# Another order of VectorE's side work in the 128-wide self-attention of a six-stage kernel

### What does this kernel compute?

```python
def _L1_attn_ref(x, Wqkv, bqkv, Wout, bout):
    H, Dh = (16, 128)
    qkv = x @ Wqkv + bqkv
    qkv = qkv.reshape(b, s, 3, H, Dh).transpose(2, 0, 3, 1, 4)
    q, k, v = (qkv[0], qkv[1], qkv[2])
    scores = jnp.einsum('bhqd,bhkd->bhqk', q, k) * scale
    scores = jnp.where(causal[None, None, :, :], scores, NEG)
    weights = jax.nn.softmax(scores, axis=-1)
    out = jnp.einsum('bhqk,bhkd->bhqd', weights, v)
    out = out.transpose(0, 2, 1, 3).reshape(b, s, H * Dh)
    return out @ Wout + bout
...
x = x + _L1_attn_ref(_layernorm(x, axis=-1), ...)
...
# the last block; its table lookup w = lut[idx] is done ahead, in the fourth stage
def _ghost_linear(x, idx, lut):
    w = lut[idx]
    return jnp.einsum('bsh,oh->bso', x, w)
```

### What was edited?

VectorE's list: in the long step both halves of a lookup's terms are made, the first ahead of the pack's low part and the second behind it, then the queries, then both halves of the value weights' low part. In step 1 of four the first half of the next lookup's terms stands ahead of the pack's low part, in step 3 its second half; step 2 has none. Before, each step had one half of the terms at its end, and steps 1 and 2 each had a half of the value weights. The layer norm's statistics go from step 3 to step 2 of a group, and the last of the four normalisations from step 12 to step 13. ScalarE's list: the cast of a pack goes ahead of the four copies of values, and both halves of the value weights' cast go into the long step. SyncE's list: loads of indices, value weights and inputs and the stores of found rows are placed to fit, and the wait for the last group's store goes from the group's start to step 2.

```diff
@@ SyncE, group(g, last) @@
-                sp.wait_ge(stored, g * 16 + 16)
-                sp.dma_start(y[:, :, :], x_g[g]).then_inc(xres_in, 16)
-                if not last:
-                    sp.wait_ge(xn_ready, g + 1)
-                    sp.dma_start(x[:, :, :], x_g[g + 1]).then_inc(x_in_s, 16)
                 for h in range(HEADS):
+                    if h % GB == 3 and not (last and h == HEADS - 1):
+                        load_indices(s0 + (h // 2 + 1))
                     if not (last and h + 3 > HEADS + 1):
                         sp.wait_ge(w_ready, n0 + (h + 3))
                         load_pack(h + 3)
-                    if h % GB == 2 and not (last and h // GB + 2 >= QUADS):
+                    if h % GB == 0:
+                        load_indices(s0 + (h // 2 + 1))
+                    if h == 2:
+                        sp.wait_ge(stored, g * 16 + 16)
+                        sp.dma_start(y[:, :, :], x_g[g]).then_inc(xres_in, 16)
+                    if h == 0 and not last:
+                        sp.wait_ge(xn_ready, g + 1)
+                        sp.dma_start(x[:, :, :], x_g[g + 1]).then_inc(x_in_s, 16)
+                    if h % GB == 1 and not (last and h // GB + 2 >= QUADS):
                         sp.wait_ge(wv_ready, g * QUADS + (h // GB + 2))
                         load_quad(h // GB + 2)
-                    if h % 2 == 1:
-                        if h > 1:
-                            store_found(s0 + (h // 2 - 1))
-                        if not (last and h == HEADS - 1):
-                            load_indices(s0 + (h // 2 + 1))
+                    if h % GB == 1 and h > 1:
+                        store_found(s0 + (h // 2 - 1))
+                    if h % GB == 3:
+                        store_found(s0 + (h // 2 - 1))
@@ VectorE, ahead of the groups and group(g, last) @@
             dve.wait_ge(table_in, 16)
+            make_terms(0, 0)
+            low_pack(2, 2)
+            make_terms(0, 1)
...
                 n0 = g * HEADS
+                lookups = g * (HEADS // 2)
                 for h in range(HEADS):
+                    crowded = h % GB == 0
                     if h > 0:
                         row_max(n0 + h, h)
                         o_low_part(n0 + (h - 1), h - 1)
                         invert_sums(n0 + h)
-                    if made_in(("Q", h + 1), last):
+                        if not crowded and made_in(("Q", h + 1), last):
+                            q_out(n0 + (h + 1), h + 1)
+                        if crowded:
+                            make_terms(lookups + h // 2, 0)
+                        if h % GB == 1:
+                            make_terms(lookups + (h // 2 + 1), 0)
+                        if h % GB == 3:
+                            make_terms(lookups + h // 2, 1)
+                        low_pack(n0 + (h + 2), h + 2)
+                        if crowded:
+                            make_terms(lookups + h // 2, 1)
+                    if crowded:
                         q_out(n0 + (h + 1), h + 1)
-                    low_pack(n0 + (h + 2), h + 2)
-                    if h % GB in (1, 2) and not (last and h // GB == QUADS - 1):
-                        low_quad(g * QUADS + (h // GB + 1), h % GB - 1)
+                        if not (last and h // GB == QUADS - 1):
+                            low_quad(g * QUADS + (h // GB + 1), 0)
+                            low_quad(g * QUADS + (h // GB + 1), 1)
                     if h == HEADS - 2 and not last:
                         low_xnT(g + 1)
-                    if h == 3 and not last:
+                    if h == 2 and not last:
...
-                    if 9 <= h <= 12 and not last:
-                        j = h - 9
+                    if h in (9, 10, 11, 13) and not last:
+                        j = (9, 10, 11, 13).index(h)
...
-                    make_terms(g * (HEADS // 2) + h // 2, h % 2)
...
                 if not last:
                     invert_sums(n0 + HEADS)
+                    make_terms(lookups + HEADS // 2, 0)
+                    low_pack(n0 + (HEADS + 2), HEADS + 2)
+                    make_terms(lookups + HEADS // 2, 1)
@@ ScalarE, ahead of the groups and group(g, last) @@
             v_out(0, QUADS, True)
+            high_pack(2, 2)
...
                         normalise(n0 + h)
+                        high_pack(n0 + (h + 2), h + 2)
                         if h % GB == 0:
                             v_out(g * QUADS + h // GB, h // GB)
-                    high_pack(n0 + (h + 2), h + 2)
-                    if h % GB in (1, 2) and not (last and h // GB == QUADS - 1):
-                        high_quad(g * QUADS + (h // GB + 1), h % GB - 1)
+                    if h % GB == 0 and not (last and h // GB == QUADS - 1):
+                        high_quad(g * QUADS + (h // GB + 1), 0)
+                        high_quad(g * QUADS + (h // GB + 1), 1)
...
                 if not last:
                     normalise(n0 + HEADS)
+                    high_pack(n0 + (HEADS + 2), HEADS + 2)
                     v_out(g * QUADS + QUADS, QUADS)
```

### Where does the old version spend its time?

One profiled execution on the slowest core, in us unless ns is written; L12 is line 12 of the kernel. 1 busy time (PEld: TensorE's weight loads), 2 busy tenths in 40 slices (PEclk: granted clock), 3 DMA queues, 4 the chain that ended last, 5 costly groups with the idle time before them and its releaser, 6 DMA issues. The chain is left out here.

```text
span 3785.0 us, 53782 instructions
## 1 busy us (share of the span) xinstructions
PE 3249.7 (86%) x17236; PEld 2186.4 (58%) x17332; DVE 2039.4 (54%) x4041; ACT 1743.2 (46%) x4658; POOL 1492.8 (39%) x1101
## 2 busy tenths in 40 slices
PE   7899799999999993465689898989995888859999
PEld 5666344444444441222477777777774666647777
DVE  4333566666666654888466656566664444342221
ACT  3333466666666664445444444444442455441111
POOL 2121355555554551111166676676774333310000
PEclk8888899999999996777799999999996877779999
DMA  2000100000000003111322322323223101030000
GB/s 78 33 33 23 39 15 19 14 19 11 22 11 22 11 14 117 36 42 35 108 95 77 124 78 92 112 89 101 90 68 111 41 6 46 23 135 34 33 22 12
DMA packets 76080, 198.23 MB, mean 52 GB/s; under 512 B 5792, under 2 KB 7328, under 8 KB 72736
## 3 DMA queue, kind: packets, MB, share of 16 engines
q1 hardware_dynamic: 75936, 196.27, 15.6%
HBM read 162.56 MB, written 33.69 MB: 52 GB/s over the span
## 5 line engine op out<-in xcount | busy, mean ns | idle before, releaser
L778 POOL TENSOR_TENSOR ma_probs<-ma_probs,ma_rsum 128x512 f32<-128x512 f32 x512 | 520.3, 1040 | 487.4 <-DVE ma_rsum L798 487.2
L1573 POOL TENSOR_TENSOR sb_terms<-sb_terms 128x1040 f32<-128x1040 f32 (+2 forms) x160 | 518.7, 3242 | 339.6 <-DVE sb_terms L1656 332.0
L792 DVE TENSOR_REDUCE ma_negmax<-ma_scores 128x1 f32<-128x512 f32 x512 | 327.3, 681 | 124.6 <-PE ma_scores L934 123.8
L859 ACT ACTIVATE ma_probs<-ma_scores,ma_negmax 128x512 f32<-128x512 f32 x512 | 347.7, 686 | 20.1 <-DVE ma_negmax L792 15.5
L943 PE MATMUL ma_work<-ma_ident,ma_probs 128*128 128x128 f32 x2048 | 309.6, 284 | 10.1 <-DVE ma_kT_low L806 6.9
L943 PEld LDWEIGHTS ma_work<-ma_ident,ma_probs 128*128 128x128 f32 x2048 | 217.5, 141 | 136.2 <-issue 112.2
L881 ACT COPY ma_probsT<-ma_work 128x512 f32<-128x512 f32 x256 | 149.9, 586 | 215.6 <-PE ma_work L943 215.6
L954 PE MATMUL ma_obank<-ma_probsT,ma_v 128*64 128x512 f32 x1024 | 247.8, 605 | 0.8 <-ACT ma_probsT L881 0.8
L1656 DVE TENSOR_SCALAR sb_terms<-sb_idx,sb_table 128x520 f32<-128x520 int32 x512 | 241.2, 542 | 0.0
L320 POOL TENSOR_TENSOR gq_probs<-gq_probs,gq_rsum 128x512 f32<-128x512 f32 x128 | 132.9, 1039 | 233.9 <-DVE gq_rsum L382 233.8
L1730 ACT ACTIVATE sb_probs<-sb_ring,sb_negmax 128x128 f32<-128x128 f32 x256 | 90.5, 365 | 282.8 <-DVE sb_negmax L1631 282.8
(11 more groups left out here) (318 smaller groups left out, 7709.0 us busy)
## 6 DMA issues: line engine op xcount, KB each, us to landing
sb_w_raw<-in_sb_packs SPq DMA_DIRECT2D x66, 768.0 KB, 4.6
sb_wv_raw<-in_sb_w_quads SPq DMA_DIRECT2D x16, 1024.0 KB, 5.5
sb_idx<-in_tm_indices SPq DMA_DIRECT2D x32, 260.0 KB, 2.7
looked_up<-sb_found SPq DMA_DIRECT2D x32, 260.0 KB, 5.0
tm_row_low<-looked_up SPq DMA_DIRECT2D x5, 1040.0 KB, 12.0
sa_x<-in_x SPq DMA_DIRECT2D x4, 1024.0 KB, 9.2
sa_xres<-in_x SPq DMA_DIRECT2D x4, 1024.0 KB, 7.6
stream<-sa_y SPq DMA_DIRECT2D x4, 1024.0 KB, 5.2
```

The lines of the kernel that those rows point to most:

```text
L778: pool.tensor_tensor(probs[:, r, :], probs[:, r, :], rsum[:, r:r + 1].broadcast_to([P, D]), ALU.mult).then_inc(probs_ready, 1)
L792: dve.tensor_reduce(negmax[:, u % KEPT:u % KEPT + 1], scores[u % RING][:, :], AX.X, ALU.max, negate=True).then_inc(negmax_ready, 1)
L859: act.activation(probs[:, r, :], scores[u % RING][:, :], ACT.Exp, bias=negmax[:, r:r + 1], accum_out=sums[:, r:r + 1]).then_inc(exps_ready, 1)
L1573: pool.tensor_tensor(out, left, right, ALU.add).then_inc(sums_made, 1)
```

### How fast was the old version?

| what | before |
|---|---|
| time, median of 3 | 3783.56 us (3783.07 to 3786.88) |
| the profiled execution's own time | 3786.86 us |
| its span | 3785.0 us |
| TensorE busy (PE) | 3249.7 us, 86% |
| VectorE busy (DVE) | 2039.4 us, 54% |
| ScalarE busy (ACT) | 1743.2 us, 46% |
| GpSimd busy (POOL) | 1492.8 us, 39% |
| TensorE's granted clock, mean | 0.905 of full speed |

### What happened to the run time?

New time over old: 1.0147, so slower.

The changed kernel takes 3840.09 us (3837.53 to 3840.64, four runs) against 3783.32 us before (3781.67 to 3786.88): a ratio of 1.0147 with a 95% interval of 1.013 to 1.0165. It is slower by 57 us, where 61 us of gain were forecast. The time went into the stage that was changed: from the first transpose of its inputs to its last output matmul it takes 1066 us (1850.3 to 2916.7) and took 1013 us (1848.4 to 2861.2).

What follows compares the result with a forecast made beforehand. The prediction took TensorE, waiting on VectorE, to bound the 128-wide attention stage. Waits of about 46, 8 and 7 us would go, together 61 us: 3783.6 - 61 = 3722 us, with 3698 to 3752 us holding it 8 times in 10.

Steps and rivals of the forecast that it cites:

- TensorE loses its time to VectorE: In the 128-wide attention stage, TensorE bounds and waits 83.4 us for low outputs, keys and the next inputs' low part.
- The waits come from order, not from too much work: VectorE reaches the low output late in short steps (TensorE stands 3.21 us), yet idles 7.31 us in the long step.
- The three terms of the sum, 46, 8 and 7 us: TensorE's waits expected to go: about 46 of 58.0 us (low output), 8 of 15.6 (keys), 7 of 9.8 (next inputs).
- No work is added: VectorE's value halves (2.30 us) and half of the terms (4.33 us) only move into the long step.
- one way to end slower: GpSimd lags in the long step, VectorE and queries wait; 16 steps lose about 6 us each, about 3815 us; slower: 0.08.

### Why was the prediction wrong?

The main cause of the loss: the change put VectorE's second half of the lookup terms close behind the first, where GpSimd is adding the first half, and while a GpSimd addition runs, such an instruction of VectorE does not run. A term of 0.48 us stood for 4.91 us beside an addition. From the second long step on, a half of the terms of 3.28 us took 4.3 to 12.8 us there, the second half always 10.8 us or more, and VectorE's busy time in the whole kernel grew by 228.6 us with not one instruction more. The queries stand behind those terms, and TensorE waited for them. With one half of the terms back at the end of each step (and the index loads and row stores that go with them in their old places) the kernel took 3757.14 us instead of 3840.09 us.

Point by point:

- "TensorE loses its time to VectorE": right, before and after. With GpSimd's additions cut to 8 of 520 columns VectorE got faster, and the old order took 3690.67 us, 93 us less.
- "The waits come from order, not from too much work": half right. With those short additions the new order was 32.0 us faster than the old one (3658.66 against 3690.67 us). With the whole additions order also sets what VectorE's instructions cost, and that half was missing.
- The three terms of the sum, 46, 8 and 7 us of TensorE's waits (for the low output, the keys and the next group's inputs) that would go: measured 27.1 us (59.3 to 32.2), 16.5 us (17.4 to 0.9) and 9.8 us, 53.4 us for 61 forecast. Most of the gain was there, but the total hides that the largest term came to little more than half of its forecast and the second to twice its own.
- "No work is added": this is the step that failed. The forecast carried the moved pieces over at the lengths that they had in the old order, 4.33 us for a half of the terms, 2.30 us for a value half, and put nothing into the sum for what they would meet. A half took 4.33 us at a place where GpSimd had mostly not begun or was nearly done. In one long step of the changed kernel the two halves took 8.06 and 10.91 us and the two value halves 8.55 us instead of 2.4 us, and the queries, behind the terms in the same list, came 4.09 us too late for the score. Over the stage these are 92.5 us of waits that were not there before. With the 53.4 us that went, TensorE's idle time grew by 39 us. The stage grew by 53.6 us between the two traces; the other 14 us are recorded as busy time of TensorE, at a mean granted clock of 0.94 instead of 0.96, and how much of them is real stays open, since the trace of before lacks 64 matmul records of this stage.
- The forecast named one way to end slower, at about 3815 us and with a small chance: GpSimd falls behind, VectorE stands waiting for its sums ahead of the second half, and the queries come late. The place was right, the mechanism was not. There is no idle time ahead of the terms (0.0 us), and when GpSimd was made to start the additions of each long step later, the kernel got 28 us faster, not slower.
- The hint was in the profile before: the same 8 terms took 3.27 to 3.29 us in some steps and 4.33 us in others, and one value half 1.22 or 2.30 us. I took the long ones as prices; they were short ones with a wait inside. What a moved piece costs depends on what the other engine is doing at the place where it arrives.

### What carries over to other kernels?

Before moving work within VectorE's list, sort it by what GpSimd's additions stopped here. They stopped the terms and the normalisations (TENSOR_SCALAR from SBUF to SBUF) and the low parts of weights (TENSOR_TENSOR with both inputs in SBUF). They did not stop what is fed from PSUM (queries, row maxima, low outputs), nor the reciprocals and the layer norm's statistics (RECIPROCAL, BATCH_NORM_STATS2), though these stay in SBUF. Here a half that feeds GpSimd did better followed by work that is not stopped, as it was at the end of each step; a producer's next half close behind the first meets its own consumer. When one shape has two durations in a trace, ask what ran beside the longer one before using either as a price.

### What did the runs show of the hardware that I had not expected?

The hold is whole and goes both ways: VectorE's term waited 4.91 us for the end of an addition, and an addition that took 4.59 us elsewhere took 6.13 us behind a pack's low part. It reaches more than the terms: a value half of 1.22 us took 3.89 us in the mean after the change, and with the stores issued earlier a normalisation of 0.54 us took 3.79 us in the mean (45.5 us for 12). It does not reach everything in SBUF: the reciprocals kept 0.17 us with additions beside them. And it was there all along: with short additions the kernel before was 2.5% faster.
